# A column transform shared by three engines and new job orders in an eight-core fused kernel

## The chip, the cores and the metric

The kernel runs on all 8 cores of one Trainium2 chip. Each core has five engines that run their own instruction streams and wait for one another by semaphores: TensorE (PE in the rows; PEld is its weight load), VectorE (DVE), ScalarE (ACT), GpSimd (POOL) and SyncE (SP), which here only issues DMAs. The metric is the device time in microseconds (us) of the slowest core. The trace is of one execution, on its slowest core (core 3).

## What is computed

The input is a batch of 16 images of 256x256. Three steps follow one another, each with the image's 256 rows as tokens of 256 features. First a gated wavelet filter:

```python
img = x[..., 0]
cur = img
for _ in range(3):
    cur, h, v, d = _dwt2(cur)          # Haar step in both directions
    details.append((h, v, d))
aw = sigmoid(cur.reshape(B, -1) @ Wa + ba)
rec = cur * aw[:, :, None]
for (h, v, d), (Wd, bd) in zip(reversed(details), det_params):
    w = softmax(stack([h, v, d]).reshape(B, -1) @ Wd + bd)
    rec = _idwt2(rec, h * w[:, 0], v * w[:, 1], d * w[:, 2])
```

Then `h = h + attention(layernorm(h))`, causal, with 16 heads of 16 features. Then `h = h + ffn(layernorm(h))`, where the ffn is a gated recurrence over the 16 images, `c = f * c + i * g` with gates that depend on the image and on `c`, and an output `tanh(x @ wo.T + c_final @ uo.T + bo)`.

## The kernel before

Every core does the wavelet step, K and V of all 16 images; each core owns 32 of the 256 tokens of every image, for which it does queries, attention and the recurrence. All arithmetic on TensorE is in f32, K and V by three products of split parts (`xt_hi`, `xt_lo`, `wh_hi`, `wh_lo`).

The path of an image n is a chain over the engines. `haar(n)` transforms the columns by six operations (L348, L350; image 0 on VectorE, the others on GpSimd). Job `Y` (TensorE, L1483) transforms the rows and `take_y` (ScalarE, L564) copies the result to `yh`. `image_dots(n, half)` (VectorE, L983) makes ten dot products of `yh` with the transformed weight maps `wmap`. For each pair of images `tok_sums`, job `SUM`, `take_logits`, `tok_exps` and `tok_weights` turn the dots into four weights per row; `scale_bands` applies them (ScalarE for images 0 to 3, L583, GpSimd for the others, L397). Job `Z` (L1531) transforms the rows back; `variances` (ScalarE, L606), `reciprocal_std` (GpSimd, L408, L410) and `take_x` (ScalarE, L615) normalise; job `TX` (L1539) transposes to feature-major, `take_xt_hi` and `take_xt_lo` (L1132) split it, and jobs `K` and `V` (L1467, twelve products each) use it. `Q`, `S` (L1630), softmax, `T0`/`T1` (L1639), `PV` and `WO` are the attention; `SCAN`, and from image 11 on `STATE` (L1605), is the recurrence. `MEAN` (L1521) gives the mean of each token of a pair; `take_means` (VectorE, L1070) copies it, and `keep_std` (GpSimd, L416, L419) needs it before SP gathers the core's own tokens of an image by DMA (`own<-xs`). `reciprocal_std(n)` waits for the gather of image n-2.

The weight maps have a path of their own at the start. `map_raw` holds the three maps; columns 0 to 127 need no column transform, columns 128 to 255 need one or two Haar steps, depending on the row, into `map_half`. In the kernel before VectorE does all of it (L951 to L959: six operations of `tensor_tensor`, two copies). TensorE then transforms the rows (L1491 on the raw columns, L1494 on `map_half`), into the PSUM banks of jobs `MAP` 0 to 2, and ScalarE (L553 to L559) and VectorE (L965, L966) scale the results into `wmap`. All dots wait for the whole of `wmap`.

Every engine runs its jobs in an order that is written out in the source: `PE_PROGRAM` for TensorE, a list of calls for each of the others. An engine that waits holds up all that is behind it. PSUM results of TensorE go round five banks (`STAGE_BANKS`); a job waits until the job five places earlier in that ring has been copied out. `("WARM", n)` stands for n products of ones whose result nobody reads; 14 of them precede the program.

Of the kernel before, what the change touches and what calls it, by code (L numbers as in the profile page):

```python
# [87 lines left out]
def back_group(image):  # L88
# [25 lines left out]
    ("STATE", 13), ("G", 4), ("PUT_X", 14), ("STATE", 14), ("WARM", 2), ("PUT_X", 15), ("STATE", 15), ("X", 4),  # L114
    ("CU", 0),
# [24 lines left out]
def build(nc, x, maps, first_consts, second_consts, late_consts, qkv, ffn, rest, out):  # L140
    ctx = ExitStack()
    with ctx:
# [64 lines left out]
        neg_half = sb("neg_half", [P, TILES])  # L207

# [50 lines left out]
        map_cols, map_done = sem("map_cols"), sem("map_done")  # L259
# [131 lines left out]
        def _(pool):  # L391
# [116 lines left out]
            reciprocal_std(9)
            scale_bands(10)
            keep_std(8)  # L510
            reciprocal_std(10)
            scale_bands(11)
            keep_std(9)
            own_features(1, OUTER)
            haar(pool, "pool", 14)
            reciprocal_std(11)
            own_features(1, INNER)
# [417 lines left out]
        def _(dve):  # L935
# [32 lines left out]
            for j in range(3):  # L968
                taken(dve, "MAP", j)
# [884 lines left out]
```

## Time and profile before

| | |
|---|---|
| median of 3 runs | 230.58 us (230.06 to 231.15) |
| the profiled execution | 228.81 us |
| its span on core 3, first to last instruction | 226.9 us (the eight cores: 222.4 to 226.9) |
| busy share of the span | PE 89%, VectorE 76%, ScalarE 66%, GpSimd 51% |
| mean granted TensorE clock on core 3 | 0.948 of full speed |
| HBM read and written | 9.18 MB and 0.52 MB |

### The profile page before, as it was taken

How to read it: one execution, taken by the hardware profiler on the slowest of the kernel's cores; microseconds unless marked ns; L12 is line 12 of the kernel's file. 1: busy time of each engine (PE TensorE's matmuls, PEld its weight loads, DVE VectorE, ACT ScalarE, POOL GpSimd, SP SyncE). 2: the span in 40 equal slices, each digit the busy share in tenths (PEclk: the TensorE clock that was granted, in tenths of full speed). 3: DMA queues.
4: the chain of work that ended last, by engine and by line, in shares of the span. 5: the costliest groups of instructions: out<-in, count | busy, mean ns of one | idle time of the engine just before them, and what ended most of it. 6: DMA issues, size and time to landing. Idle time of an engine off the chain costs nothing.

```text
span 226.9 us, 7876 instructions; the slowest of 8 cores (222.4 to 226.9 us)
## 1 busy us (share of the span) xinstructions
PE 200.9 (89%) x2882; PEld 165.2 (73%) x2882; DVE 171.8 (76%) x902; ACT 148.9 (66%) x483; POOL 116.2 (51%) x263
## 2 busy tenths in 40 slices
PE   8179586998889999998999999999999999999880
PEld 8155373886667777677788788688879898888860
DVE  1097999867888999998888988898657559674355
ACT  0032438567989789978998877797897986502013
POOL 0489206109993999759341997275594100351003
PEclk9758969599999999999999999999999999999997
DMA  5999950000000000000000000000000000000003
GB/s 156 267 325 335 352 185 0 3 9 7 15 0 10 3 0 7 7 9 3 3 8 7 6 4 3 10 12 6 6 4 1 3 3 6 12 4 3 3 3 92
DMA packets 3813, 10.72 MB, mean 47 GB/s; under 512 B 832, under 2 KB 1856, under 8 KB 3520
## 3 DMA queue, kind: packets, MB, share of 16 engines
q1 hardware_dynamic: 3632, 9.97, 13.6%
q8 instruction: 23, 0.38, 0.7%
q10 hardware_dynamic: 144, 0.26, 0.4%
q14 instruction: 14, 0.11, 0.2%
HBM read 9.18 MB, written 0.52 MB: 43 GB/s over the span
## 4 chain that ended last, share of the span: by engine, by line
PE 59%; DVE 12%; POOL 11%; ACT 8%; DMA 6%; issue 3%; SPq 1%; DVEq 0%; POOLq 0%
PE stage L1467 24%; PE stage L1531 5%; PE stage L1639 4%; DMA map_raw<-maps_in_d 4%; PE scores L1630 4%; DVE dot_junk L983 3%; PE scores L1605 3%; POOL yh L397 3%; PE stage L1539 3%; PE stage L1483 2%; PE small L1566 2%; PE stage L1657 2%; PE small L1467 2%; PE small L1567 2%; POOL rstd L410 2%
## 5 line engine op out<-in xcount | busy, mean ns | idle before, releaser
L983 DVE CUSTOM_DVE_ANT_1 dot_junk<-yh,wmap 128x128 f32<-128x128 f32 (+1 forms) x144 | 43.5, 361 | 1.5 <-ACT yh L564 1.5
L397 POOL TENSOR_SCALAR yh<-yh,band_s 128x64 f32<-128x64 f32 (+2 forms) x48 | 31.6, 674 | 3.5 <-DVE y_mean L1063 3.3
L624 ACT ACTIVATE probs<-scores,neg_max 128x128 f32<-128x128 f32 x64 | 26.6, 437 | 0.0
L1113 DVE CUSTOM_DVE_ANT_0 scores<-scores,const 128x128 f32<-128x128 f32 x64 | 21.3, 379 | 5.2 <-PE scores L1630 5.2
L408 POOL TENSOR_SCALAR var<-var 128x2 f32<-128x2 f32 x16 | 3.9, 242 | 40.7 <-ACT square_junk L606 35.5
L632 ACT ACTIVATE probs<-probs,row_inv_sum 128x128 f32<-128x128 f32 (+1 forms) x60 | 24.3, 468 | 0.0
L1467 PE MATMUL stage<-xt_hi,wh_hi 128*128 128x256 f32 x64 | 21.4, 335 | 1.0 <-DVE xt_lo L1132 1.0
L1467 PE MATMUL stage<-wh_hi,xt_hi 128*128 128x256 f32 x64 | 19.9, 311 | 0.0
L1531 PE MATMUL stage<-yh,const 128*128 128x512 f32 x32 | 16.9, 610 | 2.2 <-POOL yh L397 1.5
L1467 PE MATMUL stage<-xt_hi,wh_lo 128*128 128x256 f32 x64 | 18.4, 288 | 0.0
L1467 PE MATMUL stage<-xt_lo,wh_hi 128*128 128x256 f32 x64 | 18.4, 288 | 0.0
L1467 PE MATMUL stage<-wh_hi,xt_lo 128*128 128x256 f32 x64 | 18.4, 287 | 0.0
L1467 PE MATMUL stage<-wh_lo,xt_hi 128*128 128x256 f32 x64 | 18.3, 286 | 0.0
L1483 PE MATMUL stage<-y,const 128*128 128x512 f32 x32 | 17.0, 630 | 0.3 <-DVE y L350 0.3
L1639 PE MATMUL stage<-const,probs 128*128 128x128 f32 x96 | 16.0, 279 | 1.3 <-ACT xs L615 1.3
L597 ACT COPY probs_t<-stage 128x384 f32<-128x384 f32 x32 | 15.3, 498 | 2.0 <-PE stage L1639 2.0
L615 ACT ACTIVATE xs<-stage,rstd 128x256 f32<-128x256 f32 x32 | 13.5, 479 | 4.0 <-POOL rstd L410 4.0
L1467 PEld LDWEIGHTS stage<-xt_hi,wh_hi 128*128 128x128 f32 x64 | 12.6, 196 | 3.8 <-issue 3.4
L1566 PE MATMUL small<-c_parts,u_parts 128*128 128x64 bf16 x132 | 15.3, 189 | 0.0
L1567 PE MATMUL small<-c_parts,u_parts 128*128 128x64 bf16 x132 | 15.2, 190 | 0.0
L1568 PE MATMUL small<-c_parts,u_parts 128*128 128x32 bf16 x132 | 15.1, 178 | 0.0
L1569 PE MATMUL small<-c_parts,u_parts 128*128 128x32 bf16 x132 | 15.1, 176 | 0.0
(173 smaller groups left out, 682.3 us busy)
## 6 DMA issues: line engine op xcount, KB each, us to landing
xin<-x_in_d SPq DMA_DIRECT2D x8, 512.0 KB, 17.0
w_rest<-rest_in_d SPq DMA_DIRECT2D x1, 1280.0 KB, 19.3
w_ffn<-ffn_in_d SPq DMA_DIRECT2D x1, 1024.0 KB, 22.8
map_raw<-maps_in_d SPq DMA_DIRECT2D x1, 768.0 KB, 9.9
qkv_raw<-qkv_in_d SPq DMA_DIRECT2D x1, 768.0 KB, 13.4
own<-xs SPq DMA_DIRECT2D x32, 16.1 KB, 1.8
const<-second_in_d SPq DMA_DIRECT2D x1, 448.0 KB, 11.3
out<-h SPq DMA_DIRECT2D x3, 128.0 KB, 1.8
```

The lines of the kernel that those rows point to most:

```text
L397: last = pool.tensor_scalar(yh[:, at, :, first:end], yh[:, at, :, first:end], band_s[:, n, b:b + 1], None, ALU.mult)
L597: act.copy(probs_t[:, 2 * (n % 2) + m], bank(f"T{m}", n)[:, 0:SC_W]).then_inc(free_sem(f"T{m}", n), 1)
L624: act.activation(probs[:, n % 2, m, first:end], scores[:, m, first:end], ACT.Exp, scale=-1.0, bias=neg_max[:, j:j + 1], accum_out=row_sum[ ...
L632: act.activation(probs[:, n % 2, m, first:end], probs[:, n % 2, m, first:end], ACT.Copy, scale=row_inv_sum[:, j:j + 1]).then_inc(probs_rea ...
L983: dve.tensor_tensor_reduce(junk, yh[:, at, :, first:end], weights, 1.0, 0.0, ALU.mult, ALU.add, level_dots[:, n, 0:1] if col == 9 else dot ...
L1113: last = dve.tensor_tensor_reduce(at, at, causal[:, first:end], 1.0, HIGHEST, ALU.add, ALU.min, neg_max[:, 2 * m + part:2 * m + part + 1])
L1467: last = pe.matmul(dst, lhs, rhs, start=(n == 0), stop=(n == len(terms) - 1))
L1483: pe.matmul(bank("Y", n), row_fwd, y[:, n % Y_RING].rearrange("p i c -> p (i c)"), start=True, stop=True)\
L1531: pe.matmul(bank("Z", n), row_inv, yh[:, at].rearrange("p i c -> p (i c)"), start=True, stop=True)\
L1566: pe.matmul(both, u_parts[:, 0, w, k, cols], two, start=(k == 0), stop=False)
L1567: pe.matmul(both, u_parts[:, 1, w, k, cols], two, start=False, stop=False)
L1639: last = pe.transpose(bank(f"T{m}", n)[:, cols], probs[:, n % 2, m, cols], ident)
```

## The change

The maps' column transform is split over three engines. GpSimd makes the two low bands of all rows (`map_low`) ahead of its first image; ScalarE makes the parts of `map_half` that are plain copies (`map_copies`); VectorE keeps the first step and the second step of rows 0 to 63 (`map_high`, `map_next`), and does `haar(0)` before them. The six row products become a job `ROWS` of three and the three `MAP` jobs; `Y` 0 and four warm-ups precede `ROWS`, eight more follow `MAP`. ScalarE has a first copy of two columns (`act_spare`). The order of jobs is new on TensorE, VectorE, ScalarE and GpSimd. The DMAs of SP stand in the same order as before, with images 0 and 1 in the first of them and the maps in the second.

```diff
+    ("Y", 0), ("WARM", 4), ("ROWS", 0), ("MAP", 0), ("MAP", 1), ("MAP", 2), ("WARM", 8), ("Y", 1), ("Y", 2), ("Y", 3),
...
+            def map_low():
+                pool.wait_ge(map_in, 16)
+                pool.tensor_tensor(map_half[:, :, 64:96], *map_pairs(raw_map[:, :, 192:256], ALU.subtract))
+                pool.tensor_tensor(map_half[:, :, 96:128], *map_pairs(raw_map[:, :, 192:256], ALU.add))\
+                    .then_inc(map_low_done, 1)
+
             pool.wait_ge(dve_set, 1)
+            map_low()
             haar(pool, "pool", 1)
...
+            def map_copies():
+                act.wait_ge(map_in, 16)
+                act.copy(map_half[64:P, :, 0:64], raw_map[64:P, :, 128:192]).then_inc(map_copied, 1)
+                act.wait_ge(map_low_done, 1)
+                act.copy(map_half[96:P, :, 64:128], raw_map[96:P, :, 192:256]).then_inc(map_copied, 1)
+
+            def scale_low():
                 act.wait_ge(first_const_in, 16)
+                act.wait_ge(map_copied, 2)
+                act.wait_ge(map_low_done, 1)
                 act.wait_ge(map_cols, 2)
...
+            act.wait_ge(dve_set, 1)
+            act.copy(act_spare[:, :], neg_half[:, :])
+            map_copies()
             take_y(0)
-            split_wh(0)
+            scale_map(0)
+            scale_low()
...
+            haar(dve, "dve", 0)
+            map_high()
+            map_next()
+            scale_map(1)
+            scale_map(2)
+            map_scaled()
             image_dots(0, 0)
             image_dots(0, 1)
-            split_wh(0)
             image_dots(1, 0)
             image_dots(1, 1)
...
+            split_wh(0)
             split_wh(1)
             tok_sums(1)
+            take_means(0)
             take_logits(1)
+            image_dots(4, 0)
             take_xt_lo(0)
             tok_weights(1)
-            image_dots(4, 0)
             image_dots(4, 1)
-            split_u_left(0)
-            take_xt_lo(1)
-            take_means(0)
...
+            def job_rows(_):
+
+                pe.wait_ge(map_in, 16)
+                for each in range(3):
+                    pe.matmul(bank("MAP", each)[:, 0:256].rearrange("p (i c) -> p i c", i=TILES), map_rows1,
+                              map_raw[:, each, :, 0:128], start=True, stop=True)
+
             def job_map(j):
 
-                if j == 0:
-                    pe.wait_ge(map_in, 16)
...
+                pe.wait_ge(map_cols, 1)
+                pe.wait_ge(map_copied, 1)
```

The order tables are long; three places of them follow as the instructions stand in the compiled programs. The line numbers differ by the lines that the change adds: Haar is L348 and L350 before and L355 and L357 after, `take_y` L564 and L588, the dots L983 and L1006.

VectorE at its start, before (behind its five memsets; the last row is the first of `haar(0)`):

```order
L951 TENSOR_TENSOR map_half<-map_raw 64x6x64
L952 TENSOR_TENSOR map_lo<-map_raw 64x384
L953 COPY map_half<-map_raw 64x6x64
L954 TENSOR_TENSOR map_half<-map_raw 32x6x32
L955 TENSOR_TENSOR map_half<-map_raw 32x6x32
L956 COPY map_half<-map_raw 32x6x64
L958 TENSOR_TENSOR map_half<-map_lo 64x6x32
L959 TENSOR_TENSOR map_half<-map_lo 64x6x32
L348 TENSOR_TENSOR dve_lo<-xin 128x256
```

The same place after the change:

```order
L355 TENSOR_TENSOR dve_lo<-xin 128x256
L357 TENSOR_TENSOR y<-xin 128x2x128
L355 TENSOR_TENSOR dve_lo<-dve_lo 128x128
L357 TENSOR_TENSOR y<-dve_lo 128x2x64
L355 TENSOR_TENSOR y<-dve_lo 128x2x32
L357 TENSOR_TENSOR y<-dve_lo 128x2x32
L973 TENSOR_TENSOR map_half<-map_raw 64x6x64
L974 TENSOR_TENSOR map_lo<-map_raw 64x384
L979 TENSOR_TENSOR map_half<-map_lo 64x6x32
L980 TENSOR_TENSOR map_half<-map_lo 64x6x32
```

`haar(0)` now stands first, and four of the eight operations on the maps have gone to other engines.

TensorE from `SUM` 0 (the first row) to the first product of `K` 0 (the last row), before. The rows on `qkv_raw` are `WH`, those on `yh` are `Z`, those on `const,xs` are `TX`, those on `ones` alone are warm-ups:

```order
L1512 MATMUL stage<-level_dots,ones 128x24
L1463 MATMUL small<-ones 128x128 x4
L1467 MATMUL stage<-qkv_raw,const 128x256 x4
L1531 MATMUL stage<-yh,const 128x512 x2
L1539 MATMUL stage<-const,xs 128x128 x4
L1512 MATMUL stage<-level_dots,ones 128x24
L1463 MATMUL small<-ones 128x128 x3
L1467 MATMUL stage<-xt_hi,wh_hi 128x256
```

The same place after (`y_mean` is `MEAN` 0, `stage<-y` is `Y` 5):

```order
L1544 MATMUL stage<-level_dots,ones 128x24
L1496 MATMUL stage<-qkv_raw,const 128x256 x4
L1563 MATMUL stage<-yh,const 128x512
L1492 MATMUL small<-ones 128x128 x3
L1553 MATMUL stage<-y_mean,const 128x4
L1496 MATMUL stage<-qkv_raw,const 128x256 x4
L1544 MATMUL stage<-level_dots,ones 128x24
L1571 MATMUL stage<-const,xs 128x128 x4
L1563 MATMUL stage<-yh,const 128x512
L1512 MATMUL stage<-y,const 128x512
L1496 MATMUL stage<-xt_hi,wh_hi 128x256
```

`MEAN` 0, the third `WH`, `SUM` 1, `TX` 0, `Z` 1 and `Y` 5 now stand in one run ahead of `K` 0, without warm-ups among them; `MEAN` 0 and `Y` 5 stood behind `K` 0 before.

GpSimd from `scale_bands(4)` (L397, L404 after) on, before. `var` is the first operation of `reciprocal_std`, `xs` are `keep_std`:

```order
L397 TENSOR_SCALAR yh<-yh,band_s 128x2x32 x2
L348 TENSOR_TENSOR haar_lo<-xin 128x256
L350 TENSOR_TENSOR y<-xin 128x2x128
L348 TENSOR_TENSOR haar_lo<-haar_lo 128x128
L350 TENSOR_TENSOR y<-haar_lo 128x2x64
L348 TENSOR_TENSOR y<-haar_lo 128x2x32
L350 TENSOR_TENSOR y<-haar_lo 128x2x32
L408 TENSOR_SCALAR var<-var 128x2
L410 TENSOR_TENSOR rstd<-var,neg_half 128x2
L397 TENSOR_SCALAR yh<-yh,band_s 128x2x128
```

The same place after:

```order
L404 TENSOR_SCALAR yh<-yh,band_s 128x2x32 x2
L355 TENSOR_TENSOR haar_lo<-xin 128x256
L357 TENSOR_TENSOR y<-xin 128x2x128
L355 TENSOR_TENSOR haar_lo<-haar_lo 128x128
L357 TENSOR_TENSOR y<-haar_lo 128x2x64
L355 TENSOR_TENSOR y<-haar_lo 128x2x32
L357 TENSOR_TENSOR y<-haar_lo 128x2x32
L423 TENSOR_TENSOR xs<-var,rstd 128x2
L426 COPY xs<-means 128x2
L423 TENSOR_TENSOR xs<-var,rstd 128x2
L426 COPY xs<-means 128x2
L415 TENSOR_SCALAR var<-var 128x2
```

The Haar between the two scalings is image 9's before and image 10's after (image 9's has gone ahead of `scale_bands(4)`), and two `keep_std` have come between it and `reciprocal_std(4)`.

## Rows read from the trace of the kernel before

**Rows 1.** The page: busy time, and the clock in 40 slices of 5.7 us.

```profile
PE 200.9 (89%) x2882; PEld 165.2 (73%) x2882; DVE 171.8 (76%) x902; ACT 148.9 (66%) x483; POOL 116.2 (51%) x263
...
PEclk9758969599999999999999999999999999999997
```

**Rows 2.** Windows: length, busy us of each engine, granted clock, DMA share, GB/s.

```profile
60.00:80.00 20.00, 17.43 (x254) 13.17 (x254) 17.98 (x109) 17.04 (x59) 16.02 (x34) 1.00 0.03 7
80.00:100.00 20.00, 18.87 (x234) 14.44 (x232) 18.82 (x97) 18.41 (x59) 17.61 (x36) 1.00 0.02 4
...
120.00:140.00 20.00, 20.00 (x368) 17.11 (x366) 17.59 (x94) 16.75 (x58) 15.48 (x36) 1.00 0.02 5
```

**Rows 3.** Timeline of the start: start and length in us, engine, line, work.

```profile
7.17 0.61 POOL L348 TENSOR_TENSOR haar_lo<-xin 128x256 f32<-128x256 f32 x1 [6.74 <-DMA xin<-x_in_d]
...
11.09 0.55 DVE L951 TENSOR_TENSOR map_half<-map_raw 64x384 f32<-64x384 f32 x1 [9.24 <-DMA map_raw<-maps_in_d]
...
11.21 2.90 PE L1491 MATMUL stage<-map_raw,const 128*128 128x256 f32 x6 [4.85 <-DMA map_raw<-maps_in_d]
...
15.03 0.41 DVE L348 TENSOR_TENSOR dve_lo<-xin 128x256 f32<-128x256 f32 x1
...
15.16 1.65 PE L1494 MATMUL stage<-map_half,const 128*128 128x128 f32 x6 [1.06 <-DVE map_half L959]
...
16.44 0.63 DVE L350 TENSOR_TENSOR y<-dve_lo 128x64 f32<-128x64 f32 x1
16.48 0.61 ACT L553 ACTIVATE wmap<-map_half,const 128x384 f32<-128x384 f32 x1
...
17.24 0.45 ACT L558 ACTIVATE wmap<-stage,const 128x256 f32<-128x256 f32 x1
...
18.04 0.33 DVE L966 TENSOR_SCALAR wmap<-stage,const 128x128 f32<-128x128 f32 x1
...
19.84 0.71 DVE L983 CUSTOM_DVE_ANT_1 dot_junk<-yh,wmap 128x256 f32<-128x256 f32 x1 [1.47 <-ACT yh L564]
```

**Rows 4.** VectorE's small dots by line: 19.8 to 24.4 us, then 24.9 to 27.5 us.

```profile
L983 DVE CUSTOM_DVE_ANT_1 dot_junk<-yh,wmap 128x128 f32<-128x128 f32 x6 | 2.7, 510 | 0.0
...
L983 DVE CUSTOM_DVE_ANT_1 dot_junk<-yh,wmap 128x128 f32<-128x128 f32 x6 | 1.4, 283 | 0.0
```

**Rows 5.** The chain that ended last, in order of time: start, us, what.

```profile
17.12 1.94 PE stage L1483 x2
...
39.66 0.70 DVE xt_lo L1132
...
40.50 2.90 PE stage L1467 x12
...
43.62 2.68 PE stage L1467 x12
...
64.63 1.44 PE stage L1467 x12
66.08 0.87 PE stage L1483 x2
...
195.45 2.71 PE stage L1467 x24
```

**Rows 6.** A window of two microseconds, columns as in Rows 2.

```profile
42.00:44.00 2.00, 2.00 (x11) 2.00 (x11) 2.00 (x19) 0.56 (x2) 0.00 (x0) 0.50 0.00 0
```

**Rows 7.** TensorE's transposes of image 2, timeline, with the idle time before them.

```profile
53.56 0.63 PE L1539 MATMUL stage<-const,xs 128*128 128x128 f32 x4 [0.65 <-ACT xs L615]
```

**Rows 8.** TensorE's waits for GpSimd's scalings: us in total, times, longest.

```profile
PE stage L1531 <- POOL yh L397: 1.5, 3, 0.8
```

**Rows 9.** GpSimd, timeline: `scale_bands(4)`, and its idle time before `reciprocal_std(5)`.

```profile
59.10 3.12 POOL L397 TENSOR_SCALAR yh<-yh,band_s 128x256 f32<-128x256 f32 x4
...
72.83 0.22 POOL L408 TENSOR_SCALAR var<-var 128x2 f32<-128x2 f32 x1 [3.54 <-ACT square_junk L606]
```

More of the change, by code:

```diff
@@ L309, in gate_sums, with map_pairs @@
             return scores[:, n % 2, 0:3 * KT * OWN].rearrange("p (g q) -> p g q", q=OWN)
+        raw_map = map_raw[:, :, :, :].rearrange("p j i c -> p (j i) c")
+        def map_pairs(src, op):
+            pairs = src.rearrange("p n (c two) -> p n two c", two=2)
+            return pairs[:, :, 0], pairs[:, :, 1], op
         def map_levels(j):
@@ L510, in _ @@
             keep_std(8)
+            keep_std(9)
+            haar(pool, "pool", 13)
+            scale_bands(11)
             reciprocal_std(10)
-            scale_bands(11)
-            keep_std(9)
+            haar(pool, "pool", 14)
+            keep_std(10)
             own_features(1, OUTER)
-            haar(pool, "pool", 14)
+            haar(pool, "pool", 15)
             reciprocal_std(11)
             own_features(1, INNER)
+            reciprocal_std2(1)
             scale_bands(12)
-            haar(pool, "pool", 15)
-            keep_std(10)
-            reciprocal_std2(1)
+            keep_std(11)
             reciprocal_std(12)
-            keep_std(11)
             keep_std(12)
@@ L526, in _ @@
             reciprocal_std(13)
+            scale_bands(14)
+            reciprocal_std(14)
+            own_features(2, OUTER)
             keep_std(13)
-            scale_bands(14)
-            own_features(2, OUTER)
-            reciprocal_std(14)
             scale_bands(15)
+            keep_std(14)
+            reciprocal_std(15)
+            keep_std(15)
             own_features(2, INNER)
             own_features(3, OUTER)
-            reciprocal_std(15)
             own_features(3, INNER)
             reciprocal_std2(2)
-            reciprocal_std2(3)
-            keep_std(14)
-            keep_std(15)
             own_features(4, OUTER)
             own_features(4, INNER)
+            reciprocal_std2(3)
             reciprocal_std2(4)
@@ L763, in _ @@
+            take_k(5)
+            normalise(3, 1)
             take_v(5)
[L764 removed]
             take_xt_hi(6)
[L766 to L769 removed]
+            take_probs_t(3, 1)
+            tok_exps(4)
+            take_y(11)
+            split_u_high(2)
             exps(4, 0)
+            variances(7)
+            exps(4, 1)
+            normalise(4, 0)
+            take_x(7)
             take_k(6)
[L772 removed]
@@ L967, in _, with map_scaled @@
                     .then_inc(free_sem("MAP", j), 1)
-            for j in range(3):
-                taken(dve, "MAP", j)
-            dve.wait_ge(map_done, 1)
+            def map_scaled():
+                for j in range(3):
+                    taken(dve, "MAP", j)
+                dve.wait_ge(map_done, 1)
             def image_dots(n, half):
@@ L1289, in _ @@
             take_xt_lo(4)
+            row_maxima(2, 0)
             take_logits(3)
-            split_u_left(1)
-            row_maxima(2, 0)
             row_maxima(2, 1)
+            invert_sums(2, 0)
+            image_dots(8, 1)
+            take_means(2)
+            invert_sums(2, 1)
             tok_weights(3)
-            image_dots(8, 1)
-            invert_sums(2, 0)
+            row_maxima(3, 0)
+            row_maxima(3, 1)
             take_attention(0)
+            split_u_left(0)
@@ L1298, in _ @@
+            image_dots(9, 0)
+            invert_sums(3, 0)
             take_xt_lo(5)
-            invert_sums(2, 1)
-            row_maxima(3, 0)
+            image_dots(9, 1)
             take_queries(2)
-            image_dots(9, 0)
-            row_maxima(3, 1)
-            image_dots(9, 1)
-            invert_sums(3, 0)
-            take_means(3)
             tok_sums(4)
             invert_sums(3, 1)
+            image_dots(10, 0)
+            take_logits(4)
+            take_xt_lo(6)
+            take_means(3)
@@ L1323, in _ @@
+            invert_sums(5, 0)
+            take_means(4)
+            take_queries(3)
+            invert_sums(5, 1)
+            split_u_left(1)
+            split_u_low(0)
+            image_dots(11, 1)
+            split_u_left(2)
+            tok_sums(5)
             split_u_low(1)
-            take_xt_lo(7)
-            add_attention(0)
-            take_queries(3)
+            row_maxima(6, 0)
             split_u_low(2)
-            take_means(4)
-            image_dots(11, 0)
-            invert_sums(5, 0)
@@ L1383, in _ @@
             row_maxima(10, 0)
-            tok_sums(7)
-            row_maxima(10, 1)
+            next_state(3)
             take_xt_lo(12)
             take_logits(7)
+            keep_x(1)
+            row_maxima(10, 1)
+            tok_weights(7)
+            invert_sums(10, 0)
+            invert_sums(10, 1)
             take_scan(4)
             take_attention(4)
-            invert_sums(10, 0)
-            invert_sums(10, 1)
-            tok_weights(7)
             next_state(4)
@@ L1484, in job_y @@
                     .then_inc(full_sem("Y", n), 1)
-            def job_map(j):
-                if j == 0:
-                    pe.wait_ge(map_in, 16)
-                    for each in range(3):
-                        pe.matmul(bank("MAP", each)[:, 0:256].rearrange("p (i c) -> p i c", i=TILES), map_rows1,
-                                  map_raw[:, each, :, 0:128], start=True, stop=True)
-                    pe.wait_ge(map_cols, 2)
+            def job_rows(_):
[3 more added lines that the diff above has]
+                              map_raw[:, each, :, 0:128], start=True, stop=True)
+            def job_map(j):
+                pe.wait_ge(map_cols, 1)
+                pe.wait_ge(map_copied, 1)
                 pe.matmul(bank("MAP", j)[:, 256:384].rearrange("p (i c) -> p i c", i=TILES), map_rows2,
@@ L1695, in job_cu @@
                 last.then_inc(full_sem("CU", 0), 1)
-            run = {"MAP": job_map, "Y": job_y, "WH": job_wh, "SUM": job_sum, "MEAN": job_mean, "Z": job_z, "TX": job_tx,
+            run = {"ROWS": job_rows, "MAP": job_map, "Y": job_y, "WH": job_wh, "SUM": job_sum, "MEAN": job_mean, "Z": job_z, "TX": job_tx,
                    "K": job_k, "V": job_v, "SCAN": job_scan, "Q": job_q, "S": job_s, "T0": lambda n: turn_probs(n, 0),
```

407 lines of the change are left out of this document (192 added, 215 removed), and 41 rows, old and new, of the table PE_PROGRAM.

## The prediction

> **What bounds the kernel now.** I read the page first, then the stages by windows, then the chain of waits and the timelines of the start. The page says that TensorE is busy for 89% of the span and no other engine comes near [rows 1]. The windows say where the other 11% are: from 120 to 140 us TensorE is busy in 20.00 of 20.00 us at full clock, from 60 to 100 us it stands still for 2.57 + 1.13 = 3.7 us in 40, while VectorE is busy in 36.8 of them [rows 2]. So the second half is TensorE's own work, and time can come only from its idle time in the first half, from its slow clock, and from the dependent steps at the end. The reader should see two things in the first 50 us. One is how long the start is: the maps are there at 11.09 us, image 0 was there at 7.17 (it comes with image 1, on which GpSimd begins then), and the first dot starts at 19.84, behind eight operations on the maps, then Haar 0 (15.03 to 16.44 + 0.63, so 2.04 us), then `Y` 0 [rows 3]. The other is the clock: in the clock line of the page it falls to 0.5 near 40 us [rows 1], in the window 42 to 44 it is 0.50 with TensorE fully busy [rows 6], and `K` 0 and `V` 0 take 2.90 and 2.68 us where the same twelve products later take 1.44 [rows 5].
>
> **The change part by part.** That images 0 and 1 come ahead of the maps was so before: SP's DMAs stand in the same order. It counts nothing.
>
> *The first dot.* Haar 0 on VectorE now runs while the maps are still coming: 7.17 + 2.04 = 9.2 us. TensorE has been idle since its first warm-ups, and in this stretch `Y` 0 took 1.94 us at the low clock [rows 5]: it ends at 11.1. Four warm-ups have the shape of a `MAP` product, 1.65 / 3 = 0.55 each at the low clock [rows 3]: 13.3. `ROWS` are the products that took 2.90, `MAP` those that took 1.65 [rows 3]; their inputs (two operations of 0.55 on VectorE behind 11.09, a copy on ScalarE) are ready by then, so the work taken off VectorE ends earlier, but TensorE sets the pace. ScalarE's first copy of two columns costs nothing: it lies in the time in which ScalarE waits for the maps. If the clock is back at `MAP`, they end at 13.3 + 2.90 + 0.83 = 17.0; ScalarE scales map 0 from 16.6 on and then the low bands and ends at 18.2 (about 0.7 and 0.9 us, by 0.45 and 0.61 for the larger operation of each and half as much for the smaller [rows 3]), VectorE at 17.9. I take 18.0 for the first dot, 1.8 earlier than now. If the clock is back before `ROWS`, 13.3 + 1.45 + 0.83 and 0.9 for the last scaling give 16.5, with ScalarE's end 16.7; if it stays low throughout, 17.85, and 1.56 as from the end of the last `MAP` product at 16.81 to the last scaling at 18.37 now [rows 3], give 19.4.
>
> *From the first dot to K 0.* Now these lie 40.50 - 19.84 = 20.7 us apart, and it is VectorE's row of work that fills them, with `xt_lo` 0 as its end [rows 3, 5]. The new order puts half of image 4's dots ahead of `xt_lo` 0: about 1.5 us (five dots; the small ones take 0.28 [rows 4], and I take half as much again for the wide ones and let them overlap a little). A copy of means adds 0.15. GpSimd loses its early start (it now makes the low bands of the maps, then image 1, where it made image 1 during the wait), so its four Haars end about when its five do now, near 24 us, and VectorE's dots, which start 1.8 us earlier, run 1.8 us longer beside them. A small dot took 0.51 us beside GpSimd and 0.28 behind it [rows 4], so that costs 1.8 x (1 - 0.28 / 0.51) = 0.8. `K` 0 then starts at 18.0 + 20.7 + 1.5 + 0.15 + 0.8 = 41.2: **+0.7**, bounds -0.6 and +2.0 with the bounds of the first dot. The moved `split_wh` 0 stays on this path and counts nothing. The Trainium skill (SBUF — State Buffer, Who interferes with whom) says that a VectorE instruction with two SBUF inputs and a GpSimd instruction that reads SBUF exclude one another for a whole instruction. If each dot waited out one of GpSimd's operations of about 0.45 us, it would take 0.73, not 0.51; over the whole overlap of 6 us I estimate 1.0 us more than by the rows, which would make the sum 2.1 in place of 3.1.
>
> *Work moved ahead of K 0.* `Y` 5 is done before `K` 0, in time in which TensorE waits for VectorE anyway; it no longer follows `V` 0: **-0.9** (0.87 at full clock [rows 5]; zero if GpSimd's Haar 5, now behind `reciprocal_std(0)`, is late).
>
> *The clock at K 0.* Now `K` 0 comes after short pieces of work with waits between. After the change `WH` 2, `SUM` 1, `TX` 0, `Z` 1 and `Y` 5 stand in one row behind `MEAN` 0. In this trace the clock came back within a `K` 0 and a `V` 0 (5.6 us) of solid work [rows 5, 6], so I take it to be full from `K` 0 on: 2.90 + 2.68 - 2 x 1.44 = **-2.7**, or 0 if it is not.
>
> *Image 2.* `take_means(0)` now stands before `K` 0 and no longer behind `xt_lo` 1, so `keep_std(0)`, the gather of image 0 and `reciprocal_std(2)` behind it come early, and `TX` 2 need not wait its 0.65 us [rows 7]: **-0.65**, or 0.
>
> *The middle.* GpSimd takes Haar 9, 10 and 11 ahead of `scale_bands` 4, 5 and `reciprocal_std(5)`. The first two are room that GpSimd has when it starts 3 us earlier and the 3.54 us that it stands idle at 69 us [rows 9]. But `reciprocal_std(4)` now follows `keep_std(2)` closely and waits for its gather, and `scale_bands(5)` behind it is late for `Z` 5. TensorE waited 1.5 us for scalings so far [rows 8]; I add **+0.9** as new waits here. The bounds: -2, if half of the 3.7 us of idle time [rows 2] goes, and +4.6, see the third rival. What waits behind a late `Z` is `TX` and with it `K`.
>
> *The end.* 24 products of `FI` and `G` for the fourth group, 2.71 us [rows 5], stood ahead of `SCAN` 10 and now stand behind `PV` 7, partly in the time in which TensorE waits for VectorE's last attention; a third of them (`G`) now follows `STATE` 11 and with `X` 3 delays `STATE` 12. I take **-0.5**, between 0 and -1.8.
>
> The sum: 0.7 - 0.9 - 2.7 - 0.65 + 0.9 - 0.5 = -3.15 us. Against the profiled execution's own 228.81 us that is 225.7; that execution lies 1.8 us below the median, so against the median of 230.58 it is **227.4 us**.
>
> **The rivals.** *The clock does not come back.* If the waits for VectorE before `MEAN` 0 and `K` 0 are still long enough to keep it at 0.50 through `V` 0, the 2.7 us stay: 230.1 us. For it: TensorE still waits for the scaling ahead of `Z` 0 and for `split_wh` 0 ahead of `MEAN` 0, as it waited for other work of VectorE there before. Against it: the solid row behind them. The Trainium skill (TensorE: Matmul & The Clock Gate, HAM oscillation) says that a kernel whose TensorE is fed in bursts falls back to the low clock burst after burst; by that rule this case, or the next, is the one to expect.
>
> *The low clock lasts into K 1 (the other side).* `K` 1 waits for `xt_lo` 1, which on VectorE is now behind `tok_weights(1)` and three halves of dots. If TensorE reaches `K` 1 over a microsecond early, still on the low clock, `K` 1 and `V` 1 cost twice as much as well: 230.1 + 2 x 1.4 = 232.9 us, slower. It decides whether `K` 1 starts before the clock is full. For it: VectorE has more to do ahead of `xt_lo` 1. Against it: they ran at full clock so far, and the row before `K` 0 is denser.
>
> *GpSimd becomes the bound of the middle.* If TensorE waits for more than a whole scaling of 3.1 us [rows 9] in all, once for `Z` 5 and half as long again for `Z` 6, the middle costs 4.6 in place of 0.9: 231.1 us. For it: three Haars pulled forward, and a new wait for the gather. Against it: 3.54 us of idle time there.
>
> **How the numbers follow.** The forecast has 0.60, with its own range 225.6 to 229.3; the clock staying low through `V` 0 0.15; GpSimd 0.13, from part of its price (229) to all of it; the clock low through `V` 1 0.12. A measurement of this kernel can tell about 0.5%, 1.15 us, from no change. Faster by more: 0.58 of the first, 0.03 of the second, 0.04 of the third, 0.65. Within: 0.02, 0.12 and 0.07, 0.21. Slower: 0.02 of the third, beyond its price, and the fourth, 0.14. The range 225.4 to 231.4 leaves out most of the fourth case and a little of the first.
>
> **What would show it.** The first dot near 18.0 us and between 16.7 and 19.4; `K` 0 near 41 us, that is no earlier than now, with its twelve products in about 1.45 us and the windows 40 to 46 at clock 1.00; `TX` 2 with no wait; TensorE's waits for `yh` of GpSimd above 1.5 us in all; `STATE` 12 earlier after `PV` 7 by up to 1 us. The prediction is wrong if the clock is at 0.50 in `K` 0, if `K` 0 starts after 43 us, or if TensorE's idle time between 60 and 100 us passes 7 us.

## The result, and the profile after

The changed kernel took 226.86 us in the median of four runs (225.88 to 227.66), beside four runs of the kernel before with a median of 230.32 us (227.71 to 231.15): a ratio of 0.989, 95% interval 0.9842 to 0.9937. Repeated later (12 runs beside 23 of before, whose median there was 228.96 us) it took 227.68 us: 0.9936, 0.9909 to 0.9963. It is faster in both, by 3.5 us and by 1.3 us of the medians, and the single forecast of 227.4 us fits. Its sum of -3.15 us was too large, though: the two profiled executions differ by 2.07 us (228.81 and 226.74), and 227.4 was counted from a median of before of 230.58 us, where 66 later runs of the same kernel, on three chips, had medians of 228.81 to 228.96.

The page of the slowest core after the change, core 1 with a span of 224.7 us (busy time, and the clock in 40 slices of 5.6 us):

```profile
PE 201.5 (90%) x2898; PEld 165.5 (74%) x2898; DVE 173.9 (77%) x898; ACT 150.7 (67%) x486; POOL 114.8 (51%) x265
...
PEclk9996785999999999999999999999999999999998
```

Against [rows 1] the low clock between 6 and 17 us is gone, and so is the one just behind 40 us. In their place stand two between 18 and 39 us. The windows (columns as in [rows 2]) say the same of `K` 0, and that the middle has not become denser:

```profile
42.00:44.00 2.00, 2.00 (x18) 1.88 (x18) 1.90 (x9) 1.53 (x4) 2.00 (x6) 1.00 0.03 8
60.00:80.00 20.00, 16.75 (x248) 12.58 (x245) 16.98 (x101) 17.13 (x57) 16.07 (x38) 1.00 0.03 7
80.00:100.00 20.00, 18.83 (x238) 14.78 (x236) 17.58 (x98) 18.39 (x63) 16.59 (x34) 1.00 0.02 6
120.00:140.00 20.00, 20.00 (x319) 16.01 (x318) 17.77 (x100) 15.87 (x52) 12.37 (x32) 1.00 0.02 5
```

From 42 to 44 us TensorE does 18 instructions in place of 11, at clock 1.00 in place of 0.50 [rows 6]. From 60 to 100 us it stands still for 4.42 us, a little more than the 3.70 of [rows 2].

The start, as a timeline of the same core, answers [rows 3]:

```profile
6.01 0.43 DVE L355 TENSOR_TENSOR dve_lo<-xin 128x256 f32<-128x256 f32 x1 [4.16 <-DMA xin<-x_in_d]
...
7.59 1.10 PE L1512 MATMUL stage<-y,const 128*128 128x512 f32 x2 [1.36 <-DVE y L357]
...
9.70 0.55 DVE L973 TENSOR_TENSOR map_half<-map_raw 64x384 f32<-64x384 f32 x1 [2.25 <-DMA map_raw<-maps_in_d]
...
9.72 1.56 PE L1519 MATMUL stage<-map_raw,const 128*128 128x256 f32 x6
11.12 0.90 PE L1526 MATMUL stage<-map_half,const 128*128 128x128 f32 x6
...
14.40 0.43 DVE L1006 CUSTOM_DVE_ANT_1 dot_junk<-yh,wmap 128x256 f32<-128x256 f32 x1 [0.23 <-DVE wmap L987]
```

The first dot starts at 14.40 us where it started at 19.84. And yet `K` 0 starts later than before. What lies between, in the timelines of TensorE and VectorE:

```profile
26.41 0.18 DVE L1065 TENSOR_TENSOR logit<-stage,const 128x24 f32<-128x24 f32 x1 [1.84 <-PE stage L1544]
...
31.39 1.31 PE L1563 MATMUL stage<-yh,const 128*128 128x512 f32 x2 [3.20 <-ACT yh L607]
...
38.67 0.18 DVE L1065 TENSOR_TENSOR logit<-stage,const 128x24 f32<-128x24 f32 x1 [1.62 <-PE stage L1544]
...
41.62 0.36 PE L1496 MATMUL stage<-xt_hi,wh_hi 128*128 128x256 f32 x1 [0.57 <-DVE xt_lo L1155]
```

VectorE, whose row of work fills this stretch, waits twice for TensorE's `SUM` products (1.84 and 1.62 us, at its L1065), and the windows say why:

```profile
16.00:18.00 2.00, 0.87 (x2) 0.30 (x2) 2.00 (x11) 0.00 (x0) 2.00 (x5) 1.00 1.06 329
18.00:20.00 2.00, 0.36 (x2) 0.17 (x2) 2.00 (x11) 0.59 (x1) 2.00 (x6) 0.62 1.06 367
20.00:22.00 2.00, 2.00 (x3) 0.97 (x4) 1.85 (x8) 0.00 (x0) 2.00 (x5) 0.50 0.98 307
...
28.00:30.00 2.00, 0.19 (x1) 0.00 (x0) 1.83 (x13) 1.60 (x4) 0.00 (x0) 1.00 0.98 330
...
36.00:38.00 2.00, 2.00 (x6) 1.60 (x5) 1.02 (x4) 0.11 (x1) 1.13 (x4) 0.50 0.00 0
```

TensorE, with little to do at 18 and at 28 us, is at 0.50 in the work that follows each time, and each time VectorE then waits for it.

One table carries the rest. Each row is a profiled execution, each number the median over its eight cores, in us, read from the timelines. A and B are points at which both orders have the same jobs of TensorE behind them: A ahead of `Z` 3 in the old order and of `Y` 7 in the new, B ahead of `Y` 13 and of `TX` 9. From `TX2` 4 on both orders are the same. The rows from "head alone" on are kernels of the next section; "fills" are products that compute nothing, put where TensorE waits.

| kernel | first dot | first dot to K 0 | K 0 to A | A to B | B to TX2 4 | then to TensorE's end |
|---|---|---|---|---|---|---|
| before | 17.5 | 21.3 | 14.3 | 62.45 | 87.9 | 15.1 |
| after | 14.6 | 25.1 | 11.9 | 63.45 | 87.3 | 15.0 |
| after, repeated | 14.9 | 24.6 | 11.9 | 62.6 | 87.8 | 15.0 |
| head alone | 14.2 | 23.9 | 13.7 | 62.6 | 88.1 | 15.1 |
| orders alone | 17.8 | 22.2 | 11.4 | 63.4 | 87.2 | 15.0 |
| before, with fills | 16.9 | 22.5 | 12.3 | 62.5 | 87.95 | 15.1 |
| after, with fills | 14.2 | 23.8 | 11.9 | 62.5 | 87.4 | 15.0 |

On the slowest cores (3 before, 1 after) the five stretches behind the first dot were 20.66, 14.83, 62.45, 87.94 and 15.07, and are 27.22, 12.02, 62.51, 87.42 and 15.04. So `K` 0 starts 1.1 us later (40.50 and 41.62), and 2.8 us are won behind it, nothing in the middle, 0.5 at the end: -2.2 us in all. In the medians over the cores it is less, 1.3 us, since five of the eight lose about 1 us from A to B.

### The profile page after: what moved, and what is told of

It is laid out like the page before. It is cut to its first block, busy times and chain, and to the rows that moved or that the text cites. A ratio compares the mean times of both kernels' runs of the same rounds, so it can differ in the third digit from the quotient of the medians.

```text
span 224.7 us, 7913 instructions; the slowest of 8 cores (221.1 to 224.7 us)
## 1 busy us (share of the span) xinstructions
PE 201.5 (90%) x2898; PEld 165.5 (74%) x2898; DVE 173.9 (77%) x898; ACT 150.7 (67%) x486; POOL 114.8 (51%) x265
## 4 chain that ended last, share of the span: by engine, by line
PE 65%; POOL 12%; DVE 9%; DMA 5%; ACT 4%; issue 3%; SPq 0%; DVEq 0%; POOLq 0%
PE stage L1496 29%; PE scores L1662 5%; DVE dot_junk L1006 5%; PE stage L1671 4%; PE scores L1637 4%; POOL yh L404 4%; DMA map_raw<-maps_in_d 4%; PE stage L1563 4%; PE stage L1512 3%; POOL y L357 3%; PE stage L1571 3%; PE small L1598 2%; POOL haar_lo L355 2%; PE stage L1689 2%; PE small L1496 2%
## 5 line engine op out<-in xcount | busy, mean ns | idle before, releaser
L1006 DVE CUSTOM_DVE_ANT_1 dot_junk<-yh,wmap 128x128 f32<-128x128 f32 (+1 forms) x144 | 46.0, 377 | 0.7 <-DVE wmap L987 0.2
L404 POOL TENSOR_SCALAR yh<-yh,band_s 128x64 f32<-128x64 f32 (+2 forms) x48 | 31.8, 678 | 6.2 <-DVE y_mean L1086 6.2
L648 ACT ACTIVATE probs<-scores,neg_max 128x128 f32<-128x128 f32 x64 | 27.1, 445 | 1.2 <-DVE neg_max L1136 0.9
L1136 DVE CUSTOM_DVE_ANT_0 scores<-scores,const 128x128 f32<-128x128 f32 x64 | 21.3, 383 | 7.6 <-PE scores L1662 7.4
L656 ACT ACTIVATE probs<-probs,row_inv_sum 128x128 f32<-128x128 f32 (+1 forms) x60 | 24.6, 474 | 0.0
L1512 PE MATMUL stage<-y,const 128*128 128x512 f32 x32 | 17.8, 644 | 5.2 <-POOL y L357 3.8
L1563 PE MATMUL stage<-yh,const 128*128 128x512 f32 x32 | 16.9, 611 | 5.6 <-ACT yh L607 3.2
L1496 PE MATMUL stage<-xt_hi,wh_hi 128*128 128x256 f32 x64 | 19.9, 310 | 1.4 <-DVE xt_lo L1155 1.1
L1496 PE MATMUL stage<-wh_hi,xt_hi 128*128 128x256 f32 x64 | 19.4, 303 | 0.0
L1496 PE MATMUL stage<-wh_hi,xt_lo 128*128 128x256 f32 x64 | 17.9, 279 | 0.0
L630 ACT ACTIVATE square_junk<-stage 128x256 f32<-128x256 f32 x32 | 12.2, 394 | 5.3 <-PE stage L1563 5.3
L1671 PE MATMUL stage<-const,probs 128*128 128x128 f32 x96 | 15.2, 277 | 0.4 <-ACT probs_t L621 0.4
L1496 PEld LDWEIGHTS stage<-xt_hi,wh_hi 128*128 128x128 f32 x64 | 12.1, 188 | 4.7 <-issue 2.9
L1600 PE MATMUL small<-c_parts,u_parts 128*128 128x32 bf16 x132 | 15.1, 178 | 0.0
```

The lines of the kernel that those rows point to most:

```text
L404: last = pool.tensor_scalar(yh[:, at, :, first:end], yh[:, at, :, first:end], band_s[:, n, b:b + 1], None, ALU.mult)
L648: act.activation(probs[:, n % 2, m, first:end], scores[:, m, first:end], ACT.Exp, scale=-1.0, bias=neg_max[:, j:j + 1], accum_out=row_sum[ ...
L656: act.activation(probs[:, n % 2, m, first:end], probs[:, n % 2, m, first:end], ACT.Copy, scale=row_inv_sum[:, j:j + 1]).then_inc(probs_rea ...
L1006: dve.tensor_tensor_reduce(junk, yh[:, at, :, first:end], weights, 1.0, 0.0, ALU.mult, ALU.add, level_dots[:, n, 0:1] if col == 9 else dot ...
L1136: last = dve.tensor_tensor_reduce(at, at, causal[:, first:end], 1.0, HIGHEST, ALU.add, ALU.min, neg_max[:, 2 * m + part:2 * m + part + 1])
L1496: last = pe.matmul(dst, lhs, rhs, start=(n == 0), stop=(n == len(terms) - 1))
```

## The experiments

My theory after the result: the gain is TensorE's clock at `K` 0 and `V` 0, kept full by the new orders, and a little of the tail; the earlier head is lost again to the low clock ahead of `K` 0. The rival: the head gives the gain, by its 3 us.

**Head or orders.** The first kernel is the kernel before with the new head, the second the changed kernel with the old head.

```
 kernel before -> head alone (all later orders old)
-    ("MAP", 0), ("MAP", 1), ("MAP", 2), ("Y", 0), ("Y", 1),
+    ("Y", 0), ("WARM", 4), ("ROWS", 0), ("MAP", 0), ("MAP", 1), ("MAP", 2), ("WARM", 8), ("Y", 1),
 changed kernel -> orders alone (column transform on VectorE, Haar 0 behind it)
-    ("Y", 0), ("WARM", 4), ("ROWS", 0), ("MAP", 0), ("MAP", 1), ("MAP", 2), ("WARM", 8), ("Y", 1),
+    ("ROWS", 0), ("MAP", 0), ("MAP", 1), ("MAP", 2), ("Y", 0), ("Y", 1),
...
+            map_all()
             haar(dve, "dve", 0)
-            map_high()
-            map_next()
```

> The kernel before with the new head alone: column transform on three engines, image 0's Haar and Y 0 ahead of the maps, eight warm-ups behind them; from image 1's Y on, every engine keeps its old order. Theory (the gain is in the orders: TensorE's work ahead of K 0 in one piece, and the tail): the first image dot is some 3 us earlier (near 14.5 us), but little of it is left at K 0, the granted clock from 40 to 60 us stays below 1.00 on most cores, and the time is within 1 us of before's, 229.5 to 230.5 us. Rival (the earlier head gives the gain): K 0 moves with the first dot, to about 36 us, and the time is 227 us.

> The changed kernel with its head undone: the column transform is all VectorE's again, image 0's Haar comes behind it, the maps' products stand ahead of Y 0 and there are no warm-ups in the head; all later orders are the new ones. Theory (the gain is in the orders): about 227 us, the clock from 40 to 60 us at 1.00 on all cores, STATE 12 some 2 us earlier than before, the first dot back near 17.5 us. Since the changed kernel lost its 3 us of head again before K 0, K 0 may come 0 to 1.5 us later than in it. Rival (the head gives it): 229.5 to 230.5 us.

Head alone: 228.38 us, ratio 0.9987 (0.9962 to 1.0012), no gain that can be told. Orders alone: 226.94 us, 0.9928 (0.9904 to 0.9952), which is the whole gain of the repeated changed kernel. The head brings its first dot to 14.2 us, and of the 3.3 us one is left at `K` 0. On its slowest core, core 3, the clock is low at `K` 0 again:

```profile
40.00:42.00 2.00, 2.00 (x9) 2.00 (x10) 1.86 (x10) 0.28 (x1) 0.00 (x0) 0.50 0.00 0
42.00:44.00 2.00, 2.00 (x15) 2.00 (x14) 2.00 (x17) 1.09 (x3) 0.00 (x0) 0.73 0.00 0
```

With the orders alone it is 1.00 in both windows on all eight cores. The rival falls.

**The clock alone.** If the clock at `K` 0 is the gain, the kernel before can have it with products that compute nothing, put where TensorE waits:

```
 kernel before -> before, with fills
+    ("WARM", 10),
     ("SUM", 0), ("WARM", 4), ("WH", 2), ("Z", 0), ("Z", 1),
+    ("WARM", 8),
     ("TX", 0),
```

> The kernel before with 10 more warm-up products ahead of SUM 0 and 8 ahead of TX 0, in stretches where TensorE waits; nothing else moves. Theory (the clock at K 0 and V 0 was worth 2.7 us): the granted clock from 40 to 60 us goes to 1.00, K 0's products to 1.45 us, and the time falls by 1.5 to 2.7 us, to about 228 us. Rival (the clock there is not what counts, since GpSimd's Haars or VectorE's splits end last): no change, 230.3 us, with longer waits in place of the longer products.

226.86 us, 0.992 (0.9896 to 0.9944): eighteen idle products give as much as the whole change. `K` 0 starts where it did (39.1 and 38.9 us), and the stretch from `K` 0 to A falls by 2.0 us in the median, by 2.5 from the slowest core of before to core 0 here, whose windows show the clock:

```profile
38.00:40.00 2.00, 2.00 (x20) 2.00 (x19) 0.57 (x3) 0.75 (x3) 1.92 (x7) 1.00 0.00 0
40.00:42.00 2.00, 1.22 (x11) 1.05 (x10) 1.77 (x8) 1.60 (x5) 0.20 (x2) 1.00 0.00 0
42.00:44.00 2.00, 2.00 (x19) 2.00 (x19) 1.97 (x15) 1.18 (x3) 0.00 (x0) 1.00 0.00 0
```

**The head's lost microseconds.** The same in the changed kernel, in its idle time before `K` 0:

```
 changed kernel -> after, with fills
     ("Y", 1),
+    ("WARM", 6),
     ("Y", 2),
+    ("WARM", 5),
     ("Y", 3), ("WH", 0), ("Y", 4), ("SUM", 0), ("WH", 1),
+    ("WARM", 10),
     ("Z", 0),
```

> The changed kernel with warm-up products ahead of Y 2 (6), Y 3 (5) and Z 0 (10), where TensorE waits and its clock falls to 0.50. Theory (the earlier head is lost to the low clock between 18 and 40 us): the clock stays at 1.00 there, WH 0's 3.62 us and WH 2's 3.76 us fall to about 2, K 0 comes 1.5 to 3 us earlier, and the time is 224 to 225.5 us. Rival (GpSimd's Haars set when K 0 can start, whatever the clock): K 0 stays within 0.5 us, and the time at 226.9 us.

225.89 us, 0.9899 (0.9858 to 0.994), 0.4 us above the expected range; the changed kernel itself, on another chip, had 0.9936. `K` 0 starts 1.9 us earlier than in the profile of after, at 38.0 us, and on six of eight cores the way from the first dot to it now takes 23.79 or 23.80 us: it is VectorE's list alone. VectorE's two waits for `SUM` are down to 0.19 and 0.06 us at most on all eight cores, so the low clock was their cause. Core 0, windows, the first of these waits and the start of `K` 0:

```profile
10.00:20.00 10.00, 8.61 (x54) 6.46 (x53) 9.29 (x34) 3.74 (x8) 10.00 (x21) 1.00 1.03 333
20.00:30.00 10.00, 8.47 (x45) 6.30 (x44) 9.28 (x61) 4.71 (x13) 1.84 (x5) 1.00 0.99 327
30.00:40.00 10.00, 8.09 (x48) 6.09 (x48) 9.59 (x49) 6.71 (x21) 6.63 (x16) 1.00 0.09 34
...
23.93 0.18 DVE L1065 TENSOR_TENSOR logit<-stage,const 128x24 f32<-128x24 f32 x1 [0.19 <-PE stage L1544]
...
37.36 0.36 PE L1496 MATMUL stage<-xt_hi,wh_hi 128*128 128x256 f32 x1 [0.79 <-DVE xt_lo L1155]
```

**GpSimd beside VectorE.** Even so the stretch is 2.5 us longer than before the change. The 20 dots of images 0 and 1 take 8.8 us after the change (7.6 on before's core 3, with a split of 0.6 among them). By line, 14.3 to 23.2 us of core 1 after and 26.9 to 31 us of the same core, as in [rows 4]:

```profile
L1006 DVE CUSTOM_DVE_ANT_1 dot_junk<-yh,wmap 128x128 f32<-128x128 f32 x12 | 4.9, 461 | 0.2 <-issue 0.2
...
L1006 DVE CUSTOM_DVE_ANT_1 dot_junk<-yh,wmap 128x128 f32<-128x128 f32 x6 | 1.4, 288 | 0.0
```

```
 after, with fills -> Haars held
+            pool.wait_ge(dots_done, 2 * DOTS)
             haar(pool, "pool", 3)
...
-    ("WARM", 5), ("Y", 3), ("WH", 0),
+    ("WH", 0), ("WARM", 5), ("Y", 3),
```

> The changed kernel with the fills ahead of Y 2, Y 3 and Z 0; GpSimd in addition holds Haar 3 back until VectorE has ended the dots of images 0 and 1, and WH 0 stands ahead of Y 3. Theory (VectorE's dots are slowed while GpSimd runs Haars beside them, which is where the rest of the earlier head goes): the 20 dots of images 0 and 1 take about 7 us in place of 8.8. The Haars then fall on the dots of images 2 and 3, so that K 0 gains at most 1 us and may gain nothing. Rival (the dots are slow at the start for another reason, such as the loads): the 20 dots stay at 8.8 us.

The 20 dots took 6.5 us: the Haars from image 3 on, now behind them, had cost them 2.3 of their 8.8 us. The kernel took 231.78 us, 1.0125 (1.0077 to 1.0172), and the way from the first dot to `K` 0 grew to 29.1 us, since TensorE then waited for the Haars and what stands behind them (core 0):

```profile
PE stage L1513 <- POOL y L357: 4.6, 4, 2.5
PE stage L1564 <- DVE wh_lo L1015: 3.1, 1, 3.1
```

I had expected `K` 0 to gain at most 1 us or nothing, and not a loss; here a slow dot was cheaper than a late `Y`.

**What sets K 0 with the clock full.** `xt_lo` 0 stands behind five dots of image 4 on VectorE.

```
 after, with fills -> xt_lo early
+            take_xt_lo(0)
             image_dots(4, 0)
-            take_xt_lo(0)
```

> The changed kernel with the fills ahead of Y 2, Y 3 and Z 0, and one more edit: VectorE takes image 0's xt_lo ahead of the first dots of image 4, not behind them. In the run with the fills alone K 0 waits 0.8 us for xt_lo, which VectorE starts 0.9 us after ScalarE has ended xt_hi. Theory (with the clock full, VectorE's list is the path to K 0): K 0 comes 0.8 us after the first dot sooner (23.0 in place of 23.8 us), nothing is given back later, and the time is 0.3 to 0.8 us under 225.9 us. Rival (the five dots are late next: SUM 2 or Z 4 then wait): the stretch from K 0 to TX 9 grows by as much and the time stays.

The way from the first dot to `K` 0 is 22.98 us, 0.8 less, as the theory said; and the stretch from `K` 0 to A is 13.07 in place of 11.87, as the rival said. `tok_weights(1)` still stands behind the five dots, and the next job of TensorE, the mean of the second pair (images 2 and 3), which the new order puts between `K` 0 and `V` 0, waits for it (core 0, 37 to 51.2 us; the same on all eight cores):

```profile
PE stage L1553 <- DVE y_mean L1086: 1.4, 1, 1.4
```

225.77 us, 0.9867 (0.9821 to 0.9914), not to be told from the kernel with the fills alone.

**The middle.** Two trials, one that fills TensorE's waits and one that takes a wait of GpSimd's away, beside the changed kernel on the same chip.

```
 after, with fills -> fills in the middle too
+                if pair == 1:
+                    keep_warm(4)
                 pe.wait_ge(xt_hi_ready, 2 * pair + 2)
...
+                if n in (4, 5, 6):
+                    keep_warm(5, bank("Z", n)[:, 0:P])
 changed kernel -> bands 5 early
             scale_bands(4)
+            scale_bands(5)
             haar(pool, "pool", 10)
...
-            scale_bands(5)
```

> The changed kernel itself, to be compared on one chip with the three that follow. Expected by all theories: about 227 us, 0.8 to 1.2% under before; on most cores K 0 near 40 us after a stretch of low clock between 18 and 40 us, and a second fall of the clock around 70 us.

> The changed kernel with the fills ahead of Y 2, Y 3 and Z 0, and, new, four warm-up products inside Q 1 ahead of its wait for ScalarE and five ahead of the waits of Z 4, Z 5 and Z 6 for GpSimd. Theory (the middle lost its 1 us to the clock, which falls behind these waits): the stretch between Y 7 and TX 9 falls from 63.5 to 62.5 us on every core, the clock from 56 to 80 us stays at 1.00, and the time is 0.3 to 1 us under that with the first fills alone, 225 us. Rival (the waits for GpSimd themselves are the loss): the stretch stays at 63.5 us, since the waits are as long as before and the products only fill them.

> The changed kernel with one call moved on GpSimd: image 5's bands are scaled right behind image 4's, ahead of Haar 10, in place of behind the fourth reciprocal, which waits for ScalarE. Theory (GpSimd's order in the middle costs): Z 5's wait of 1.2 us for GpSimd goes, and with it the fall of the clock behind it; the stretch between Y 7 and TX 9 falls from 63.5 to about 62 us and the time by 0.5 to 1.2 us against the changed kernel. Rival (the wait only moves, to image 4's xs or Haar 10): the stretch and the time stay within 0.3 us.

In the repeated changed kernel the clock falls to 0.50 between 62 and 76 us on five cores and stays full on three. The stretch from A to B is 62.5 us on these three and on two of the five, and 63.4 on the other three. With the middle filled the clock is full on all eight cores, and the stretch 62.5 on all. So the waits for GpSimd cost nothing there by themselves. The 0.9 us that some cores lose come only with a fall of the clock, though not with every one; why not isn't shown. The time is 226.21 us, 0.9892 (0.9863 to 0.9921), no better than with the first fills alone; where that gain went stands in the last section. Bands 5 early: 229.21 us, 1.003 (1.0 to 1.0059). A to B grew to 65.1 us; the wait moved to ScalarE's softmax and grew (core 3, 45 to 115 us), since ScalarE waited 2.18 us for GpSimd's two short `keep_std` calls, which now began 25.0 us behind `K` 0's start in place of 22.8:

```profile
PE stage L1671 <- ACT probs L656: 1.9, 1, 1.9
PE stage L1563 <- POOL yh L404: 1.1, 1, 1.1
```

**The tail.** First the old order on all four engines behind job 156 of TensorE, then the old order of TensorE's last piece alone.

```
 changed kernel -> old last piece
-    ("T1", 14), ("X", 2), ("T1", 15), ("TX2", 3), ("PUT_X", 11), ("SCAN", 10), ("PV", 7),
-    ("FI", 3), ("WO", 4), ("STATE", 11), ("G", 3), ("X", 3), ("PUT_X", 12),
+    ("T1", 14), ("X", 2), ("PUT_X", 11), ("TX2", 3), ("T1", 15), ("G", 3), ("FI", 3),
+    ("SCAN", 10), ("PV", 7), ("X", 3), ("WO", 4), ("STATE", 11), ("PUT_X", 12),
```

> The changed kernel with the old order behind job 156 of TensorE (behind V 13, T1 10 and Q 6) on all four engines. Theory (the new tail order is worth 0.5 to 0.6 us): the stretch from TX 9 to TX2 4 grows from 87.3 to 87.9 us, the rest stays, and the time is 0.5 us over the changed kernel's. Rival (the profiled runs' 2.2 us at the end come from the tail): 2 us over it, 229 us.

> The changed kernel with the old order of TensorE's last piece alone, between T1 14 and PUT_X 12 (G 3 and FI 3 ahead of SCAN 10, X 3 and WO 4 right behind PV 7); all other engines keep the new order. Theory (the new order lets STATE 12 start up to 1 us earlier): the stretch from TX 9 to TX2 4 grows by 0.4 to 0.7 us and the time by 0.2 to 0.7 us over the changed kernel's. Rival (the piece is full either way): both stay within 0.1 us.

Old tail: 231.48 us, 1.0114 (1.0067 to 1.0161), B to `TX2` 4 at 90.9 us. Old last piece: 228.98 us, 1.0003 (0.9974 to 1.0032), 89.2 us. Both are much worse than the old tail in its own kernel, 87.9 us, because the engines then stand at other places in their lists (old last piece, core 0, 112 to 222 us):

```profile
PE stage L1496 <- ACT probs_t L621: 0.9, 1, 0.9
...
PE scores L1624 <- ACT gate L709: 0.5, 1, 0.5
```

So neither trial prices the tail's order by itself; 0.5 us is the difference of two whole kernels in this stretch, and the next section says which wait it goes with.

**All together.** The fills, the fills in the middle and the early `xt_lo`:

> All edits that helped or did no harm, together: the fills ahead of Y 2, Y 3 and Z 0, those inside Q 1, Z 4, Z 5 and Z 6, and xt_lo of image 0 taken earlier. Theory (each removes a loss of its own): first dot to K 0 at 23.0 us, the stretch from Y 7 to TX 9 at 62.5 us on all cores, and 225 us or below, 1.5% under before. Rival (TensorE, no longer held up, runs into the pause of 0.7 to 0.9 us that the runs without a fall of the clock show in the scan products): not below 225.5 us.

226.47 us, 0.9895 (0.9849 to 0.9942): the rival's case. Four kernels beat the changed one's ratio of 0.9936 by 0.4 to 0.7%, all by the same fills; their intervals overlap, also with its own.

## Why the prediction came out as it did

The largest term, the clock at `K` 0, was right; that the total came so near is partly luck. Two steps ahead of it missed in opposite directions, the sum was too large, and the median it was taken from was too high.

*Maps and first dot: the step failed.* 18.0 us, bounds 16.7 to 19.4, against 14.4 on core 1 and 14.6 in the median. I took TensorE to be on the low clock until the four warm-ups were done, so that it set the pace. On core 1 it never fell there: `Y` 0 took 1.10 us and not 1.94, `ROWS` 1.56 and not 2.90, `MAP` 0.90 and not 1.65. From VectorE's first operation on the maps to the first dot it took 4.7 us, as on five other cores, where I had 6.9. On core 2 of the same execution the clock did fall (0.50 from 10 to 12 us), and there it took 6.1. The other 1.4 us of the miss are the maps, there at 9.70 us in place of 11.09; I count them as luck, since VectorE begins on the maps between 8.8 and 11.1 us on the eight cores before the change, core 3 being the last, and between 8.4 and 10.2 after it.

*From the first dot to K 0: the step failed the other way.* I had 20.7 + 1.5 + 0.15 + 0.8 = 23.2 us; it was 27.2 on core 1 and 25.1 in the median. GpSimd beside the dots cost more than the 0.8 that I gave it (20 dots at 8.8 us, against some 7.0 before), and VectorE waited 1.84 + 1.62 us for `SUM` 0 and `SUM` 1, because TensorE's clock fell to 0.50 twice (0.19 us and less with the fills). I had weighed the clock at `K` 0 only. The two misses nearly cancel, by luck, which is why `K` 0 was near its forecast, 41.6 for 41.2 us. My other estimate, in which a small dot beside GpSimd takes 0.73 us, isn't borne out: it took 0.46. That its sum of 2.1 us is close to the 2.07 between the profiled executions is chance. The Trainium skill (TensorE: Matmul & The Clock Gate, HAM oscillation) says that a TensorE fed in bursts falls back burst after burst. I had it as a rival for `K` 0, where it did not happen; it happened between 18 and 40 us (0.50 in the windows 20 to 22 and 36 to 38 above), and the fills there bear it out, with 1.00 from 10 to 40 us on core 0.

*The clock at K 0: right.* The windows from 40 to 60 us are at 1.00 on all eight cores, and on core 1 `K` 0 and `V` 0 take 1.6 and 1.5 us up to the next job; 2.7 us forecast, 2.0 to 2.5 measured by the fills in the kernel before. The 2.7 us were read on the slowest core, where the clock was at 0.50 through nearly all of `K` 0 and `V` 0; on cores 5 and 6 of the same execution the stretch from `K` 0 to A took 13.3 and 13.2 us in place of 14.8, so the median gains less. The margin was small, too: on core 1 after the change the clock was still at 0.50 in the window 36 to 38 us.

*Y 5 and image 2: too large.* -0.9 and -0.65 were forecast, about -0.45 is left (K 0 to A: 12.3 us for the old order with the clock full, 11.9 for the new). `TX` 2 has no wait, as said, and `Y` 5 is gone from the stretch. But `SUM` 2 now stands between `K` 1 and `V` 1, with a pause of 0.3 us ahead of it, and `K` 1 waits 0.2 us for VectorE's copy of the means; from the start of `K` 1 to that of `S` 0 the new order takes 3.8 us (core 1), the old one with fills 2.9 (core 0).

*The middle: +0.9 forecast; 0.1 measured on the slowest cores, 1.0 in the median of the first profile, 0.15 when repeated.* TensorE's waits for GpSimd rose as said, from the 1.5 us of [rows 8]:

```profile
PE stage L1563 <- POOL yh L404: 2.4, 2, 1.2
```

They were no loss in A to B as long as the clock stayed full, so the reason that I gave for the 0.9 us was not the right one.

*The end: right in size, wrong in the sign that I named.* -0.5 forecast, -0.5 measured between equal jobs. In the 88 us from B to `TX2` 4 TensorE of the kernel before has one wait (core 3):

```profile
205.72 0.41 PE L1672 MATMUL stage<-const,xn 128*128 128x128 f32 x2 [0.44 <-ACT xn L654]
```

It is 0.44 us on all eight cores, it stands in both other kernels with the old order there and in the old tail, and it is gone after the change, which accounts for most of the 0.5 us. I hadn't named it. I said that `STATE` 12 would start earlier after `PV` 7. From `PV` 7 to TensorE's end it is 23.0 us where it was 21.4: the `FI` and `G` products now stand behind `PV` 7, and it is `PV` 7 that comes earlier.

Of the rivals none came: no low clock in `K` 0 or `K` 1, and waits for GpSimd's scalings of 2.4 us, below the 3.1 us of the third rival.

## What to carry to other kernels

Where TensorE waits in the first part of a kernel, look in the clock line for what comes behind the wait: here 0.50 behind the waits cost 2.0 to 2.5 us at `K` 0 and `V` 0, and 3.5 us of VectorE's waiting on core 1 of the changed kernel. Products that compute nothing, put into these waits, are a cheap test of it; in the kernel before they were worth as much as a new order of every engine. And compare two orders at points at which both have the same work behind them; a marker inside the reordered part, such as `PV` 7, can move the other way than the time.

## What the runs showed that I had not expected

Where nothing holds it up in the middle, TensorE often pauses in the products of a scan, released by nothing that the profile shows. (These products are in bf16, as the row shows; not all of TensorE's arithmetic is in f32, as I wrote at the start.) In the repeated changed kernel it is 0.85 to 0.86 us at the first product of `SCAN` 1, on cores 1 to 4, which had lost nothing from A to B; the three cores that had lost 0.9 us there (0, 5 and 7) had no such pause. Core 6 had neither, and so had three cores of the first profile and four of the kernel with the first fills. On core 3:

```profile
115.11 0.19 PE L1598 MATMUL small<-c_parts,u_parts 128*128 128x64 bf16 x1 [0.85 <-issue]
```

With the middle filled all eight cores paused, for 0.4 to 0.9 us, between 115 and 185 us, one of them in products of a `PV`, and B to `TX2` 4 took 88.3 us in place of 87.3: the 0.9 us that the fills won were given back there. Why TensorE pauses is open. The Trainium skill (Runtime: NRT & Kernel Launch, Instruction fetch mechanics) says that an engine's instructions come in blocks by a DMA queue of the sequencer's own, mostly hidden. The page of the profile shows two queues of instructions, but in the trace of core 3 their last transfers ahead of this pause (114.26 to 115.11 us) begin at 110.6 and 110.8 us and the next at 116.9, so it doesn't show that a late block is the cause.
